# Attention pooling over 512 rows: one leading transfer, the second weight row spread by a matmul, dots behind 12 rows, and the last 8 rows by matmuls on token-major x

## The chip, the cores and the metric

The kernel runs on all 8 cores of one Trainium2 chip, each with 64 of the 512 rows and no exchange between them. The time is that of one execution on the device, in microseconds, taken from the slowest core. Lower is better.

## The reference

Each row has 200 tokens of 128 features, one candidate vector and a mask. A small network gives each token a score, and the row's output is the softmax-weighted sum of its tokens.

```python
att_input = jnp.concatenate([transformer_out, cand_exp, transformer_out * cand_exp], axis=-1)
h = att_input @ W1 + b1                      # W1 is (384, 128)
h = jnp.where(h >= 0, h, a * h)
scores = (h @ W2 + b2)[..., 0]
scores = jnp.where(mask, scores, -jnp.inf)
weights = jax.nn.softmax(scores, axis=-1)
return jnp.einsum('bt,btd->bd', weights, transformer_out)
```

## The kernel before

W1 is cut in three: `w1a` for x, `w1b` for the candidate, `w1c` for their product. For one row the first and third part fold into one matrix, `w_eff = w1a + w1c * cand`, and the second into a bias. `leaky(h)` is written as `a*h + (1-a)*relu(h)`; the linear part is a dot product of x with a vector `x_weights`, and the other a dot product of `relu` with `w2`.

x lies feature-major in SBUF: 128 features on the partitions, and per row 200 tokens. Four rows are a quad, and eight rows (two quads, called places) a group; the last two groups have one quad only, so there are 9. On a core the work of a group goes like this:

- `w_eff` of each row: by DVE (VectorE, `build_row`, L323) for eight of the quads, by POOL (GpSimd, `build_w`, L207 and L211) for `POOL_QUADS` = 2, 5, 7, 9, 10, 12, 14, 15. DVE reads `w1a` from a PSUM bank (`w1a_ps`, a copy by ACT), except for its first two rows.
- hidden layer: PE (TensorE, L461), a pair of rows into one of three banks; ACT (ScalarE) makes `relu` of it (L250).
- scores: PE adds the dots of x (L483) and of `relu` (L493) into `s_bank`, a quad on the four partition quadrants. `mask_and_max` (DVE, L335) masks and takes the maximum, `exps_of` (ACT, L269) the exponentials and their total.
- `cut` (DVE, L351 `less` and L356 `parts`): splits the exponentials in three bf16 parts. Both instructions have two inputs in SBUF. The last two groups are not cut.
- spread: PE copies each weight row to all 128 partitions (L523, into `w_banks`), and `weighted_sums` (DVE, L343) multiplies by x and sums, one row an instruction.
- at the end the totals are spread (L499), inverted, multiplied, and `y` is stored.

Each engine has its own list of instructions in program order, written by hand, and semaphores order them against each other. What matters here: POOL waits for `x_weights_ready` ahead of quad 5, and for `parts_ready` 1 to 4 (the ends of the cuts) ahead of its later work. The `w1a` copy in PSUM shares its bank with the spreads, so spread 0 waits for all of DVE's builds:

```python
if k == 0 and r == 0 and g == QUAD - 1:
    pe.wait_ge(built, len(DVE_QUADS) * QUAD)
```

The loads go on two queues. SP's: `first` (w1c and the candidates), 12 chunks of x and most of the mask. ACT's: `w1a`, `second` (w2's row on all partitions and small fields), `third` (w1b, b1, `row_at`) and the first masks.

## Time and profile before

| | us |
|---|---|
| median of 3 runs (58.34 to 60.53) | 59.6 |
| the profiled execution | 58.75 |
| its span, slowest core (core 3) | 57.0 |
| spans of the 8 cores | 55.1 to 57.0 |

The span runs from the first to the last instruction of a core; the execution's own time has 1.75 us more around it. Busy time in the span: PE 49.3 us (87%), DVE 40.0 (70%), ACT 32.4 (57%), POOL 21.5 (38%). A share like this is a mean over a start in which the transfers come in, a loop, and a tail, so each is read by itself.

### The profile page before, as it was taken

The numbers are of one execution on the slowest core, as the hardware profiler recorded it, in microseconds if no ns is written. First come the engines' busy times: TensorE is split into PE (matmuls) and PEld (weight loads), VectorE is DVE, ScalarE is ACT, GpSimd is POOL, SyncE is SP. The second block draws the span as 40 slices with busy tenths as digits, with TensorE's granted clock in tenths as the row PEclk, the third lists the DMA queues.
The fourth block names the chain that finished last, engine by engine and source line by source line (L and its number), as shares of the span: only waits on it lengthen the run. The fifth ranks groups of instructions, "written<-read, shape, count | busy, mean of one in ns | idle before, by whom it ended". The sixth has DMA issues, their size and how long they took to land.

```text
span 57.0 us, 1409 instructions; the slowest of 8 cores (55.1 to 57.0 us)
## 1 busy us (share of the span) xinstructions
PE 49.3 (87%) x476; PEld 33.5 (59%) x476; DVE 40.0 (70%) x210; ACT 32.4 (57%) x100; POOL 21.5 (38%) x25
## 2 busy tenths in 40 slices
PE   0997899999999799999999999999979996778400
PEld 0331849676599359759957956965946563226200
DVE  2049899746079769587867947948976958659950
ACT  0190600599879907964992992996693755651000
POOL 6109739999901990393095089400000000000000
PEclk9999999999999999999999999999999999999975
DMA  0695899999999999994000000000000000000001
GB/s 0 167 142 93 254 278 271 342 292 325 340 328 306 351 356 344 308 321 183 25 12 0 0 0 0 0 0 12 0 0 0 0 0 6 0 0 0 12 0 23
DMA packets 2743, 7.25 MB, mean 127 GB/s; under 512 B 560, under 2 KB 1456, under 8 KB 2736
## 3 DMA queue, kind: packets, MB, share of 16 engines
q1 hardware_dynamic: 2160, 6.86, 39.1%
q10 hardware_dynamic: 576, 0.29, 3.1%
q8 instruction: 4, 0.07, 0.5%
q14 instruction: 3, 0.02, 0.1%
HBM read 7.12 MB, written 0.03 MB: 126 GB/s over the span
## 4 chain that ended last, share of the span: by engine, by line
PE 57%; DVE 29%; DMA 5%; issue 4%; ACT 1%; DVEq 0%
PE h_bank L461 34%; DVE product L343 12%; PE s_bank L483 9%; DVE w_eff L323 8%; PE s_bank L493 6%; DMA w1a<-w1a_in 5%; PE w_banks L523 4%; DVE neg_score L335 2%; DVE parts L356 2%; PE h_bank L534 2%; DVE less L351 2%; ACT exps L269 1%; PE w_banks L499 1%; DVE inv_total L421 1%; PE w_banks L542 1%
## 5 line engine op out<-in xcount | busy, mean ns | idle before, releaser
L461 PE MATMUL h_bank<-x,w_eff 128*128 128x200 f32 x128 | 26.7, 356 | 0.7 <-DVE w_eff L323 0.6
L461 PEld LDWEIGHTS h_bank<-x,w_eff 128*128 128x128 f32 x128 | 22.3, 198 | 5.4 <-issue 3.2
L250 ACT ACTIVATE relu<-h_bank,bias 128x200 f32<-128x200 f32 x64 | 22.2, 432 | 2.4 <-PE h_bank L461 2.4
L343 DVE CUSTOM_DVE_ANT_0 product<-w_banks,x 128x200 f32<-128x200 f32 x60 | 18.2, 361 | 4.5 <-PE w_banks L523 4.5
L207 POOL TENSOR_TENSOR w_eff<-first 128x512 f32<-128x512 f32 x8 | 8.3, 1042 | 8.7 <-DVE parts L356 4.6
L211 POOL TENSOR_TENSOR w_eff<-w_eff,w1a 128x512 f32<-128x512 f32 x8 | 10.2, 1280 | 0.6
L269 ACT ACTIVATE exps<-neg_score,neg_max 128x200 f32<-128x200 f32 x9 | 4.2, 461 | 8.3 <-DVE neg_max L335 8.3
L323 DVE SCALAR_TENSOR_TENSOR w_eff<-first,w_banks 128x128 f32<-128x128 f32 x30 | 8.2, 341 | 0.0
L483 PE MATMUL s_bank<-x,x_weights 128*6 128x200 f32 x120 | 6.8, 334 | 0.0
L493 PE MATMUL s_bank<-relu,relu_weights 128*6 128x200 f32 x120 | 6.7, 333 | 0.0
L534 PE MATMUL h_bank<-zeros 128*128 128x512 bf16 x12 | 5.5, 632 | 1.3 <-POOL zeros L220 1.3
L335 DVE CUSTOM_DVE_ANT_0 neg_score<-s_bank,mask_add 128x200 f32<-128x200 f32 x8 | 2.9, 365 | 4.0 <-PE s_bank L493 2.7
L343 DVE DVE_READ_ACCUMULATOR2_ANT weighted<- 128x1 f32 x64 | 5.3, 83 | 0.0
L493 PEld LDWEIGHTS s_bank<-relu,relu_weights 128*6 128x6 f32 x120 | 3.2, 88 | 1.9 <-issue 0.2
L259 ACT ACTIVATE mask_add<-mask_add,row_const 128x200 f32<-128x200 f32 x9 | 4.1, 460 | 0.0
L523 PE MATMUL w_banks<-parts,ones_at 6*128 6x200 bf16 x56 | 3.0, 252 | 1.2 <-DVE parts L356 0.8
L216 POOL TENSOR_SCALAR mask_add<-mask 128x400 f32<-128x400 uint8 (+2 forms) x3 | 2.1, 692 | 4.9 <-DVE parts L356 4.9
L534 PEld LDWEIGHTS h_bank<-zeros 128*128 128x128 bf16 x12 | 1.6, 144 | 3.7 <-issue 2.4
L483 PEld LDWEIGHTS s_bank<-x,x_weights 128*6 128x6 f32 x120 | 2.3, 86 | 2.4 <-issue 1.3
L351 DVE SCALAR_TENSOR_TENSOR less<-exps,second 128x200 f32<-128x200 bf16 x7 | 3.0, 424 | 0.6 <-ACT exps L269 0.6
L356 DVE SCALAR_TENSOR_TENSOR parts<-less,second 128x200 f32<-128x200 bf16 x7 | 3.0, 427 | 0.2
L523 PEld LDWEIGHTS w_banks<-parts,ones_at 6*128 6x128 bf16 x56 | 1.0, 92 | 3.3 <-DVE parts L356 1.5
(49 smaller groups left out, 23.7 us busy)
## 6 DMA issues: line engine op xcount, KB each, us to landing
x<-x_in SPq DMA_DIRECT2D x5, 800.0 KB, 14.9
x<-x_in SPq DMA_DIRECT2D x5, 400.0 KB, 9.8
x<-x_in SPq DMA_DIRECT2D x2, 200.0 KB, 5.5
mask<-mask_in SPq DMA_DIRECT2D x1, 175.0 KB, 9.4
third<-third_in ACTq DMA_DIRECT2D x1, 96.5 KB, 6.5
first<-first_in SPq DMA_DIRECT2D x1, 96.0 KB, 2.6
second<-second_in ACTq DMA_DIRECT2D x1, 74.0 KB, 4.8
w1a<-w1a_in ACTq DMA_DIRECT2D x1, 64.0 KB, 2.8
```

Source lines behind the costliest of these rows:

```text
L207: nc.gpsimd.tensor_tensor(w_eff[:, rows, :], of("w1c").unsqueeze(1).to_broadcast([P, QUAD, H]), of("cand")[:, rows].unsqueeze(2).to_broadc ...
L211: nc.gpsimd.tensor_tensor(w_eff[:, rows, :], w_eff[:, rows, :], w1a[:, :].unsqueeze(1).to_broadcast([P, QUAD, H]), ALU.add).then_inc(pool_ ...
L250: done = nc.scalar.activation(relu[:, row, :], h_bank[pair % H_BANKS][:, i * TOKENS:(i + 1) * TOKENS], ACT.Relu, bias=bias[:, row:row + 1])
L269: nc.scalar.activation(exps[:, k % 2, :], neg_score[:, k % 2, :], ACT.Exp, scale=-1.0, bias=neg_max[:, k % 2:k % 2 + 1], accum_out=totals[ ...
L323: nc.vector.scalar_tensor_tensor(w_eff[:, row, :], of("w1c"), of("cand")[:, row:row + 1], w1a_from, ALU.mult, ALU.add).then_inc(built, 1)
L343: done = nc.vector.tensor_tensor_reduce(product[:, (r + (k == GROUPS - 1)) * QUAD + g, :], spread_at(k, g, r), x[:, row, :], scale=1.0, sc ...
L351: nc.vector.scalar_tensor_tensor(less[:, :], upper_halves(whole), of("less_high"), whole, ALU.mult, ALU.add).then_inc(less_ready, 1)
L461: done = nc.tensor.matmul(h_bank[pair % H_BANKS][:, i * TOKENS:(i + 1) * TOKENS], w_eff[:, row, :], x[:, row, :], start=True, stop=True)
L483: nc.tensor.matmul(scores(k, g), x_weights[:, row, :], x[:, row, :], start=(r == 0), stop=False)
L493: done = nc.tensor.matmul(scores(k, g), relu_weights[:, r, :], relu[:, row_of(k, r, g), :], start=False, stop=(r == n - 1))
L523: nc.tensor.matmul(spread_at(k, g, r), ones[at, r, :], weights[at], start=True, stop=True).then_inc(spread, 1)
L534: nc.tensor.matmul(h_bank[1][:, :], zeros[:, 0:P], zeros[:, 0:512], start=True, stop=True)
```

## The change

- **One leading transfer.** `lead` holds w1a, w1c, the candidates, w1b, the small fields and the first four rows of x (1269 words on each partition); x itself is now a part of that tile. DVE, POOL, ACT and PE all wait for it alone (`x_loaded[0]`). POOL's first build no longer waits for ACT's copy of `w1a`. `third` keeps `row_at` and a small matrix.
- **w2's row** comes as 512 bytes; a matmul with ones spreads it into PSUM, and the two dot products for `x_weights` read it there.
- **The order at the start.** PE does 12 warm-up matmuls with none later, the w2 row, the bias, all of quads 0, 1 and 2, then the dots of group 0.
- **DVE's builds.** Quads 8, 11 and 13 move behind cuts 1, 2 and 3 and read `w1a` from SBUF; spread 0 waits for the builds of quads 0, 1, 3, 4 and 6 only.
- **The last group.** There are 8 groups of eight rows. The last group is not cut or spread: two matmuls turn its exponentials so that tokens lie on the partitions, ACT copies them out, and 16 matmuls sum over tokens with `last_x`, a second copy of these 8 rows with tokens on the partitions (800 KB more to load, at the end of SP's queue). ACT scales by the inverse of the total and stores the result in two transfers.

```diff
-GROUP_QUADS = [2, 2, 2, 2, 2, 2, 2, 1, 1]
-GROUPS = len(GROUP_QUADS)
-GROUP_START = [sum(GROUP_QUADS[:k]) for k in range(GROUPS)]
-FULL_GROUPS, SHORT_GROUPS = 7, 2
-FULL_ROWS = FULL_GROUPS * PLACES * QUAD
-CUT_GROUPS = 7
+GROUPS = QUADS // PLACES
+LAST = GROUPS - 1
+GROUP_ROWS = PLACES * QUAD
+OUT_ROWS = LAST * GROUP_ROWS
...
-X_CHUNKS = [2, 2, 4, 4, 4, 4, 8, 8, 8, 8, 8, 4]
+X_CHUNKS = [4, 4, 4, 4, 4, 8, 8, 8, 8, 8, 4]
 X_STARTS = [sum(X_CHUNKS[:i]) for i in range(len(X_CHUNKS))]
-MASK_WITH = 5
...
-WARM_UPS = 9
-FILLS = 3
+WARM_UPS = 12
...
+BANK_QUADS = [0, 1, 3, 4, 6]
+LATE_QUADS = [8, 11, 13]
...
-FIRST = {"w1c": H, "cand": ROWS}
-SECOND = {"w2_row": H, "w2": 1, "a": 1, "b2": 1, "less_high": 1, "less_middle": 1, "part_0": 1, "place": PLACES,
+FIRST = {"w1a": H, "w1c": H, "cand": ROWS}
+SECOND = {"w1b": H, "w2": 1, "a": 1, "b1": 1, "b2": 1, "less_high": 1, "less_middle": 1, "part_0": 1, "place": PLACES,
           "place_of_column": PLACES * USED}
-THIRD = {"w1b": H, "b1": 1, "row_at": ROWS}
...
+THIRD = {"row_at": ROWS, "column_of": GROUP_ROWS * PLACES}
...
-            sp.dma_start(first[:, :], first_in).then_inc(first_loaded, 16)
+            ahead = LEAD_COLS + X_CHUNKS[0] * TOKENS
+            sp.dma_start(lead[:, 0:ahead], lead_in).then_inc(x_loaded[0], 16)
             for i, n in enumerate(X_CHUNKS):
+                if i == 0:
+                    continue
                 rows = slice(X_STARTS[i], X_STARTS[i] + n)
-                at = slice(X_STARTS[i] * P * TOKENS, (X_STARTS[i] + n) * P * TOKENS)
+                at = slice((X_STARTS[i] - X_CHUNKS[0]) * P * TOKENS, (X_STARTS[i] - X_CHUNKS[0] + n) * P * TOKENS)
                 sp.dma_start(x[:, rows, :], x_in[at].rearrange("(p n t) -> p n t", p=P, t=TOKENS)
                              ).then_inc(x_loaded[i], 16)
                 if i == MASK_WITH:
                     sp.dma_start(mask[:, EARLY_MASKS:, :], mask_in[:, EARLY_MASKS:, :]).then_inc(late_masks_loaded, 16)
+            sp.dma_start(last_x[:, :, :, :], last_x_in).then_inc(last_x_loaded, 16)
...
-            pool.wait_ge(first_loaded, 16)
-            pool.wait_ge(w1a_copied, 1)
+            pool.wait_ge(x_loaded[0], 16)
...
-            act.dma_start(w1a[:, :], w1a_in).then_inc(w1a_loaded, 16)
-            act.dma_start(second[:, :], second_in).then_inc(second_loaded, 16)
+            act.dma_start(w2_row[:, :], w2_in).then_inc(w2_loaded, 16)
             act.dma_start(third[:, :], third_in).then_inc(third_loaded, 16)
             act.dma_start(mask[:, 0:EARLY_MASKS, :], mask_in[:, 0:EARLY_MASKS, :]).then_inc(masks_loaded, 16)
-            act.wait_ge(w1a_loaded, 16)
-            nc.scalar.copy(w1a_ps, w1a[:, :]).then_inc(w1a_copied, 1)
-            act.wait_ge(second_loaded, 16)
+            act.wait_ge(x_loaded[0], 16)
...
+            act.wait_ge(bias_summed, 1)
+            nc.scalar.activation(bias[:, :], bias_ps, ACT.Identity, bias=of("b1")).then_inc(bias_ready, 1)
...
+            act.wait_ge(bias_ready, 1)
+            nc.scalar.activation(lin_bias[:, :], bias[:, :], ACT.Copy, scale=w2_lin[:, :]).then_inc(lin_bias_ready, 1)
...
-            act.wait_ge(third_loaded, 16)
-            act.wait_ge(bias_summed, 1)
-            nc.scalar.activation(bias[:, :], bias_ps, ACT.Identity, bias=of("b1")).then_inc(bias_ready, 1)
-            act.wait_ge(bias_ready, 1)
-            nc.scalar.activation(lin_bias[:, :], bias[:, :], ACT.Copy, scale=w2_lin[:, :]).then_inc(lin_bias_ready, 1)
-            relus(0)
-            for pair in range(1, 4):
+            for pair in range(6):
                 relus(pair)
...
-            for k in range(FULL_GROUPS - 1):
+            for k in range(LAST - 1):
                 exps_of(k)
                 relus(4 * k + 6)
                 mask_for(k + 1)
                 relus(4 * k + 7)
                 relus(4 * k + 8)
...
                 relus(4 * k + 9)
-            mask_for(7)
-            exps_of(6)
+            mask_for(LAST)
+            exps_of(LAST - 1)
             relus(30)
-            mask_for(8)
             relus(31)
-            exps_of(7)
-            exps_of(8)
+            exps_of(LAST)
+            act.wait_ge(last_turned, 2)
+            nc.scalar.copy(last_weights[:, :, :, :, :], last_weights_ps).then_inc(last_weights_ready, 1)
+            act.wait_ge(last_inverse_ready, 1)
+            act.wait_ge(last_summed, 1)
+            nc.scalar.activation(last_y[:, :], last_sums_bank[:, 0:D], ACT.Copy, scale=last_inverse[:, :]
+                                 ).then_inc(last_y_ready, 1)
+            act.wait_ge(last_y_ready, 1)
+            for r in range(PLACES):
+                act.dma_start(last_out[r], last_y[r::QUADRANT, :]).then_inc(last_stored, 16)
+            act.wait_ge(last_stored, 16 * PLACES)
...
-                    build_row(row, w1a_ps)
+                    build_row(row, w1a_ps if quad in BANK_QUADS else w1a)
...
-            dve.wait_ge(first_loaded, 16)
-            dve.wait_ge(w1a_loaded, 16)
+            dve.wait_ge(x_loaded[0], 16)
             for row in range(SBUF_ROWS):
-                build_row(row, w1a[:, :])
+                build_row(row, w1a)
             dve.wait_ge(w1a_copied, 1)
             for row in range(SBUF_ROWS, QUAD):
                 build_row(row, w1a_ps)
             build_w(1)
-            dve.wait_ge(second_loaded, 16)
-            for i, part in enumerate((w1a[:, :], of("w1c"))):
-                nc.vector.tensor_tensor_reduce(product[:, i, 0:H], part, of("w2_row"), scale=of("a"), scalar=0.0,
+            dve.wait_ge(w2_spread, 1)
+            for i, part in enumerate((w1a, of("w1c"))):
+                nc.vector.tensor_tensor_reduce(product[:, i, 0:H], w2_ps, part, scale=of("a"), scalar=0.0,
...
+            done.then_inc(x_weights_ready, 1)
             build_w(3)
             build_w(4)
-            build_w(6)
...
-            build_w(8)
             mask_and_max(0)
-            build_w(11)
+            build_w(6)
             cut(0)
-            build_w(13)
             for k in range(5):
                 weighted_sums(k, 0)
                 weighted_sums(k, 1)
...
                 weighted_sums(k, 2)
                 weighted_sums(k, 3)
                 cut(k + 1)
+                if k < len(LATE_QUADS):
+                    build_w(LATE_QUADS[k])
             place_totals(0, TOTALS_GROUPS, 0, TOTALS_ROWS).then_inc(totals_placed, 1)
             for g in range(QUAD - 1):
                 weighted_sums(5, g)
...
             weighted_sums(5, QUAD - 1)
             mask_and_max(6)
             cut(6)
-            mask_and_max(7)
+            place_totals(TOTALS_GROUPS, LAST, TOTALS_ROWS, OUT_ROWS).then_inc(totals_placed, 1)
+            mask_and_max(LAST)
             weighted_sums(6, 0)
             weighted_sums(6, 1)
-            mask_and_max(8)
+            dve.wait_ge(exp_ready, GROUPS)
+            nc.vector.reciprocal(last_inverse[:, :], totals[:, LAST:GROUPS]).then_inc(last_inverse_ready, 1)
             weighted_sums(6, 2)
+            dve.wait_ge(totals_spread, 2)
+            nc.vector.reciprocal(inv_total[:, TOTALS_ROWS:OUT_ROWS], last_totals_ps).then_inc(inverse_ready, 1)
             weighted_sums(6, 3)
-            for g in range(QUAD):
-                weighted_sums(7, g)
-            dve.wait_ge(exp_ready, GROUPS)
-            place_totals(5, FULL_GROUPS, TOTALS_ROWS, FULL_ROWS)
-            place_totals(FULL_GROUPS, GROUPS, FULL_ROWS, ROWS).then_inc(totals_placed, 1)
-            weighted_sums(8, 0)
-            weighted_sums(8, 1)
-            dve.wait_ge(totals_spread, 2)
-            nc.vector.reciprocal(inv_total[:, TOTALS_ROWS:ROWS], last_totals_ps).then_inc(inverse_ready, 1)
-            weighted_sums(8, 2)
-            weighted_sums(8, 3)
             dve.wait_ge(inverse_ready, 1)
-            dve.wait_ge(weights_used, sums_done(GROUPS - 1, QUAD - 1))
+            dve.wait_ge(weights_used, sums_done(LAST - 1, QUAD - 1))
             nc.vector.tensor_tensor(y[:, :], weighted[:, :], inv_total[:, :], ALU.mult).then_inc(y_ready, 1)
...
+            def turn_last_weights():
+                pe.wait_ge(relu_ready, PAIRS)
+                pe.wait_ge(exp_ready, GROUPS)
+                for c in range(2):
+                    nc.tensor.matmul(last_weights_ps[:, c].rearrange("p g r m -> p (g r m)"),
+                                     exps[:, LAST % 2, c * HALF:(c + 1) * HALF], of("column_of"), start=True, stop=True
+                                     ).then_inc(last_turned, 1)
+
+            def last_weighted_sums():
+                pe.wait_ge(last_x_loaded, 16)
+                pe.wait_ge(last_weights_ready, 1)
+                for r in range(PLACES):
+                    for c in range(2):
+                        for g in range(QUAD):
+                            done = nc.tensor.matmul(last_sums_bank[QUADRANT * g:QUADRANT * g + PLACES, 0:D],
+                                                    last_weights[:, c, g, r, :], last_x[:, c, r * QUAD + g, :],
+                                                    start=(r == 0 and c == 0), stop=(r == PLACES - 1 and c == 1))
+                done.then_inc(last_summed, 1)
...
             fill(WARM_UPS)
-            hidden_pair(0)
-            fill(FILLS)
-            hidden_pair(1)
-            pe.wait_ge(third_loaded, 16)
+            pe.wait_ge(ones_filled, 1)
+            pe.wait_ge(w2_loaded, 16)
+            nc.tensor.matmul(w2_ps, all_ones[0:1, :], w2_row[:, :], start=True, stop=True).then_inc(w2_spread, 1)
+            pe.wait_ge(x_loaded[0], 16)
             nc.tensor.matmul(bias_ps, of("w1b"), of("cand"), start=True, stop=True).then_inc(bias_summed, 1)
-            x_dots(0, range(0, 1))
-            hidden_pair(2)
+            hidden(0)
+            hidden(1)
             constants()
-            hidden_pair(3)
-            relu_dots(0, range(0, 1))
             hidden(2)
-            x_dots(0, range(1, 2))
-            relu_dots(0, range(1, 2))
+            x_dots(0)
+            relu_dots(0)
             for k in range(1, 6):
                 hidden(2 * k + 1)
                 hidden(2 * k + 2)
...
                 x_dots(k)
                 relu_dots(k)
             hidden(13)
-            hidden_pair(28)
+            hidden(14)
             spread_weights(5, (totals_ps, slice(0, TOTALS_ROWS)))
-            hidden_pair(29)
             x_dots(6)
             relu_dots(6)
-            hidden_pair(30)
-            x_dots(7)
-            relu_dots(7)
+            hidden(15)
+            x_dots(LAST)
+            relu_dots(LAST)
             spread_weights(6)
-            hidden_pair(31)
-            x_dots(8)
-            relu_dots(8)
-            spread_weights(7)
-            pe.wait_ge(max_ready, GROUPS)
-            spread_weights(8)
             pe.wait_ge(totals_placed, 2)
-            spread_totals(last_totals_ps, slice(TOTALS_ROWS, ROWS))
+            spread_totals(last_totals_ps, slice(TOTALS_ROWS, OUT_ROWS))
+            turn_last_weights()
+            last_weighted_sums()
```

On DVE, in the loop, behind the second cut. `w_eff<-lead` is a build of four rows with both tensors in SBUF; `product` and `weighted` are the weighted sums. Before:

```order
L351 SCALAR_TENSOR_TENSOR less<-exps,second 128x200
L356 SCALAR_TENSOR_TENSOR parts<-less,second 128x200
L343 ISA product,weighted<-w_banks,x 128x200
L343 ISA weighted 128x1
L343 ISA product,weighted<-w_banks,x 128x200
```

After:

```order
L341 SCALAR_TENSOR_TENSOR less<-exps,lead 128x200
L346 SCALAR_TENSOR_TENSOR parts<-less,lead 128x200
L313 SCALAR_TENSOR_TENSOR w_eff<-lead 128x128 x4
L333 ISA product,weighted<-w_banks,lead 128x200
L333 ISA weighted 128x1
L333 ISA product,weighted<-w_banks,lead 128x200
```

Four builds now stand between a cut and the sums that follow it, in three of the periods.

On PE, at the end of the program, from the spread of group 5 on. Before:

```order
L461 MATMUL h_bank<-x,w_eff 128x200 x2
L483 MATMUL s_bank<-x,x_weights 6x200 x4
L493 MATMUL s_bank<-relu,relu_weights 6x200 x4
L523 MATMUL w_banks<-parts,ones_at 128x200 x8
L461 MATMUL h_bank<-x,w_eff 128x200 x2
L483 MATMUL h_bank<-x,x_weights 6x200 x4
L493 MATMUL h_bank<-relu,relu_weights 6x200 x4
L523 MATMUL w_banks<-exps,whole_ones_at 128x200 x4
L523 MATMUL h_bank<-exps,whole_ones_at 128x200 x3
L523 MATMUL s_bank<-exps,whole_ones_at 128x200
L499 MATMUL w_banks<-totals_at,all_ones 128x24
```

After:

```order
L439 MATMUL h_bank<-lead,w_eff 128x200 x4
L459 MATMUL s_bank<-lead,x_weights 6x200 x8
L468 MATMUL s_bank<-relu,relu_weights 6x200 x8
L492 MATMUL w_banks<-parts,ones_at 128x200 x8
L474 MATMUL h_bank<-totals_at,all_ones 128x16
L499 MATMUL h_bank<-third,exps 100x16 x2
L509 MATMUL h_bank<-last_x,last_weights 2x128 x16
```

The two short groups are one, and in place of their eight spreads stand two turning matmuls and sixteen that sum.

## Rows read from the trace of the kernel before

**Rows 1.** The page, part 4: the chain's shares by engine.

```profile
PE 57%; DVE 29%; DMA 5%; issue 4%; ACT 1%; DVEq 0%
```

**Rows 2.** The chain in order of time: start, us, what; one period.

```profile
24.31 0.80 PE s_bank L483 x16
25.11 0.68 PE s_bank L493 x16
25.79 2.90 PE h_bank L461 x16
28.69 0.29 PE w_banks L523 x8
```

**Rows 3.** Stretch sums, one period: window, length, busy PE, PEld, DVE, ACT, POOL.

```profile
24.31:28.98 4.67, 4.67 (x60) 3.55 (x64) 3.52 (x20) 3.46 (x12) 2.35 (x3) 1.00 0.42 156
```

**Rows 4.** Timeline of the start, core 3: start, us, engine, instructions, idle before.

```profile
15.30 0.52 PE L493 MATMUL s_bank<-relu,relu_weights 128*6 128x200 f32 x8
...
19.30 0.11 PEld L523 LDWEIGHTS w_banks<-parts,ones_at 6*128 6x128 bf16 x5 [0.55 <-DVE w_eff L323]
19.57 0.46 PEld L483 LDWEIGHTS s_bank<-x,x_weights 128*6 128x6 f32 x16 [0.17 <-issue]
```

**Rows 5.** DMA issues between 1.95 and 2.05: KB, us to landing.

```profile
x<-x_in SPq DMA_DIRECT2D x1, 200.0 KB, 6.3
```

**Rows 6.** Stretch sums, start; last three numbers: granted clock, DMA share, GB/s.

```profile
2.85:4.30 1.45, 1.45 (x5) 0.47 (x4) 0.68 (x3) 1.32 (x2) 0.00 (x0) 1.00 1.39 140
4.30:5.70 1.40, 1.04 (x3) 0.13 (x1) 1.40 (x6) 0.00 (x0) 1.29 (x2) 1.00 0.52 94
5.70:7.10 1.40, 1.18 (x4) 1.21 (x5) 1.25 (x5) 0.89 (x3) 1.01 (x1) 1.00 0.90 254
```

**Rows 7.** Line 461 from 0 to 12: ns minimum, median, maximum.

```profile
L461 PE MATMUL h_bank<-x,w_eff x12: 332/541/672, 5.9 to 11.5; 128*128 128x200 f32 x12
```

**Rows 8.** Timeline, core 3: the dots for x_weights, and POOL beside them.

```profile
5.45 1.26 POOL L211 TENSOR_TENSOR w_eff<-w_eff,w1a 128x512 f32<-128x512 f32 x1
...
6.01 0.85 DVE L382 CUSTOM_DVE_ANT_0 product<-w1a,second 128x128 f32<-128x128 f32 x1 [0.15 <-DMA second<-second_in]
...
6.79 0.34 DVE L382 CUSTOM_DVE_ANT_0 product<-first,second 128x128 f32<-128x128 f32 x1
```

**Rows 9.** Line 207 on core 0: ns minimum, median, maximum.

```profile
L207 POOL TENSOR_TENSOR w_eff<-first x8: 1038/1044/1180, 4.5 to 33.8; 128x512 f32<-128x512 f32 x8
```

**Rows 10.** Timeline, core 3: POOL after x_weights, and the first cut.

```profile
8.09 1.04 POOL L207 TENSOR_TENSOR w_eff<-first 128x512 f32<-128x512 f32 x1 [1.38 <-DVE x_weights L360]
...
14.40 1.28 POOL L211 TENSOR_TENSOR w_eff<-w_eff,w1a 128x512 f32<-128x512 f32 x1
...
17.32 0.42 DVE L351 SCALAR_TENSOR_TENSOR less<-exps,second 128x200 f32<-128x200 bf16 x1
...
17.78 0.43 DVE L356 SCALAR_TENSOR_TENSOR parts<-less,second 128x200 f32<-128x200 bf16 x1
...
18.30 0.69 POOL L216 TENSOR_SCALAR mask_add<-mask 128x600 f32<-128x600 uint8 x1 [2.62 <-DVE parts L356]
```

**Rows 11.** Timeline of DVE in the loop: its two waits.

```profile
38.38 0.37 DVE L343 CUSTOM_DVE_ANT_0 product<-w_banks,x 128x200 f32<-128x200 f32 x1 [0.78 <-PE w_banks L523]
...
39.95 0.37 DVE L335 CUSTOM_DVE_ANT_0 neg_score<-s_bank,mask_add 128x200 f32<-128x200 f32 x1 [0.33 <-issue]
```

**Rows 12.** Timeline of the tail, core 3.

```profile
42.59 0.39 PE L499 MATMUL w_banks<-totals_at,all_ones 128*128 128x40 f32 x2
...
50.48 0.37 DVE L335 CUSTOM_DVE_ANT_0 neg_score<-h_bank,mask_add 128x200 f32<-128x200 f32 x1 [1.09 <-issue]
...
55.10 0.35 SPq L199 DMA_DIRECT2D out<-y  x1
```

**Rows 13.** The page's DMA issues: the output's store.

```profile
out<-y SPq DMA_DIRECT2D x1, 32.0 KB, 1.5
```

**Rows 14.** Stretch sums, core 4, tail: the granted clock is third from the end.

```profile
52.20:54.20 2.00, 0.62 (x2) 0.50 (x2) 1.64 (x11) 0.00 (x0) 0.00 (x0) 0.50 0.00 0
```

199 lines of the change are left out of this document (92 added, 107 removed).

## The prediction

> **What bounds the kernel now.** I read the page's engine shares first, then the chain of waits, then the loop in it, then both ends. The span is 57.0 us and the execution took 58.75, so 1.75 us lie around it; the other three runs have a median of 59.6 and a lowest of 58.34, so the profiled one lies between them. I sum against 58.75 and name the result on that scale. A measurement of this kernel tells some 2% from no change. The chain is 57% PE and 29% DVE [rows 1]. In the middle it is PE alone: x dots 0.80, relu dots 0.68, eight rows of hidden layer 2.90, spread 0.29, which is 4.67 us per group of eight rows [rows 2]. In one such period PE is busy for all 4.67, DVE for 3.52, ACT for 3.46, POOL for 2.35 [rows 3]. So the loop is PE's. The change leaves its PE work alone, and time can come only from the start and the tail, or be lost if DVE no longer fits into 4.67 us.
>
> **The start: when the lead lands.** The first group's scores are complete at 15.86 and the second group's x dots begin at 19.64; between them PE has 3.2 us of work (2.90 and 0.29), and 0.55 is a wait of spread 0 for DVE's builds of quads 8, 11 and 13 [rows 4]. The lead is 1269 words on 128 partitions, 634.5 KB; ACT's queue keeps 90.5 KB. In the trace the second x transfer landed at 1.6 + 6.3 = 7.9 us [rows 5], with 496 KB on its queue and 284.5 KB on the other, 780 in all. The queues moved 140, 94 and 254 GB/s in the slices from 2.85 to 7.10 [rows 6]. For 725 KB the same pace gives 7.3; the packets are longer (5 KB against 0.8 to 1.6), so I take T = 7.0, with 5.5 as the lower end (all of it at the 254 GB/s of the last slice) and 9.6 as the upper (the landing of the transfer that has more on its queue).
>
> **What PE does from there.** The bias product and the w2 spread are ahead of the builds (0.3 each, hidden by the transfer and DVE's first two rows). PE starts pair 0 at T + 0.75. Rows 4 to 7 have 1125 KB ahead of them where the trace had 1180 for its landing at 9.6 to 9.9, so quad 1 runs from 9.95 to 11.5, the constants 0.2, quad 2 from 11.75 to 13.25, eight x dots 0.80, relu dots 0.68 (the last relus are out at 14.0, hidden). The twelve warm-up matmuls end at 1.3 + 12 x 0.45 = 6.7, ahead of T. PE's first real matmuls took up to 672 ns against 332 later [rows 7]; should pairs 0 and 1 run so again, they end 1.0 later, which the next paragraph's wait covers. Scores at 14.8, 1.06 earlier, and hardly moved by T, since x sets it. The removed wait for three builds is the other part: if parts 0 came in time, PE would reach the second x dots at 14.8 + 2.90 + 0.29 = 18.0, or 1.65 earlier.
>
> **What is late next: POOL against the first cut.** In the trace the first dot product with two inputs in SBUF took 0.85 us, the second 0.34; the first ended as POOL's build ended, 6.71 [rows 8]. On another core POOL's first build, started during DVE's two-input row, took 1.180 instead of 1.04 [rows 9]. So each waits for the other's running instruction. The Trainium skill, "SBUF — State Buffer", section "Who interferes with whom", says the same of a VectorE instruction with two SBUF inputs and a GpSimd instruction that reads SBUF. (The new dots take w2's row from PSUM, so their 0.5 is saved.) The two steps of cut have two SBUF inputs, and before the change POOL was done with quad 9 at 15.68 while the cut began at 17.32 [rows 10]. POOL's quads 5, 7 and 9 hang on x_weights_ready. This moves: after T DVE has eight rows at 0.26 (2.1), the dots (0.7) and x_weights (0.65), so POOL goes on at T + 3.75 = 10.75 instead of 8.09. Three builds at 2.35 and the masks at 0.5 follow: quad 9's two halves end at 17.0 and 18.3. DVE wants the cut at 14.85 + 0.35 for the maximum + 1.1 for quad 6 = 16.3. less waits for the first half (17.35), the second half slips in between (it ends at 18.5), parts are ready at 18.9. Spread 0 at 18.95, x dots at 19.25: **0.4 us earlier** than 19.64 where 1.65 was to be had. For T = 6.0 this becomes 1.4 earlier, at T = 9.6 0.2 to 0.6 later.
>
> **The late builds.** Quads 8, 11 and 13 move behind cut 1, 2 and 3, with both inputs in SBUF. DVE waits there 0.78 us for the next spread, and 0.33 more ahead of the maximum [rows 11]: 1.1 us in a period, and four rows take 1.07 to 1.1 (0.27 each from start to start). They fit, with nothing over; I put 0.1 on them in all. But parts_ready also releases POOL: its build of 2.35 starts 0.09 later, as its masks at 18.30 did behind parts' end at 18.21 [rows 10], in the same place. The trace has no case in which POOL waits while DVE has one two-input row after the other; it has only single handovers. Lower bound: DVE keeps the interface for its four rows and POOL waits 1.0, which costs nothing, since quads 12, 14 and 15 are needed two groups later. Upper bound: POOL gets in after row 0 and again later, 0.85 and 1.07 (its reads) each time. I take the lower end, because DVE is first and its rows follow each other without a gap (0.61 for two), and keep the upper as a rival.
>
> **The tail.** Count from the moment S at which the sixth group's scores are complete, 39.9 in the trace, just ahead of the maximum at 39.95 [rows 11]. Before: DVE idles 1.09 for the last maximum, then does 13 sums and more without a gap; out is issued at S + 15.2, and lands 1.5 later [rows 12, 13]; the span ends at S + 17.1. After: hidden 13 and 14 2.9, spread 5 with its totals 0.9, x and relu dots 1.5: S + 5.35. DVE sums group 5 from S + 3.85, 2.6 us with the reciprocal, so the seventh maximum is at S + 6.8; the sixth exp holds ACT till 7.3, and both last relu pairs come after it, so relu dots 7 wait to S + 8.8 and end at 9.5. Maximum 9.9, exp to 10.5. Then the new chain: two turning matmuls 0.7 (four loads of 0.19, as the totals' matmul of 0.4 for two [rows 12]), copy 0.4, 16 matmuls in 32 passes at 0.04 to 0.05 as the dots 1.5, scaling 0.4: S + 13.5. ACT issues two transfers of 0.45 each, the second lands 1.5 later: S + 15.5, and the span ends at S + 15.9 to 16.0. DVE, with eight rows fewer, ends at S + 12.95 with y, off this chain. Gain 1.1. It is small for a removal of 8 sums and 8 spreads on DVE's path (2.3 us), since turning, copying and a second store take its place. The new operations' prices are the least known: 0.5 less or 1.7 more (all 2.2 us of PE work at half the clock: on one core the granted clock was 0.50 from 52.2 on [rows 14], behind a PE busy only partly).
>
> **Sum.** 58.75 - 0.4 - 1.1 + 0.1 = 57.35, forecast 57.4, 2.3% below.
>
> **Rivals.** (1) *POOL and DVE alternate in the late builds*: slower. Row 0, POOL's first half, rows 1 and 2, its second half, row 3. For it speaks that a handover by instruction is all that the trace shows [rows 8, 9]; against it that DVE's rows leave no gap. Each of the three builds then takes 1.9 us more, of which 0.1 is free, and the third has the masks as well (0.5): 1.8 + 1.8 + 2.3 = 5.9. At the start row 1 would wait too, and the 0.4 shrink to 0.2. 58.75 - 0.2 + 5.9 - 1.1 = **63.3**. The point from which it decides is any hold over 0.1 us, as DVE is then the loop's bound. That page's rule, the interface held for a whole instruction, leads here if a waiting POOL is served at each end of a row. (2) *Only one half gets in per build*: 0.85 - 0.1 three times, 58.75 - 0.4 + 2.3 - 1.1 = **59.6**. (3) *The lead lands early (below 6.2)*: the cut meets no POOL instruction, 1.5 gained at the start: **56.2**. The packets' length speaks for it, the 94 GB/s slice, with queues full, against. (4) *The tail at half clock*: + 1.7, **59.0**.
>
> **Numbers.** Forecast 0.52 (56.5 to 58.4 by T and the tail), rival 1 0.20, rival 2 0.13, rival 3 0.10, rival 4 0.05. The range from 55.9 to 61.0 leaves out rival 1. Below 57.6 (2% under 58.75) lie rival 3 and most of the forecast's case: 0.44. Above 59.9 rival 1 and half of rivals 2 and 4: 0.32. Within 2%: 0.24.
>
> **What would show it.** Lead landing between 6.5 and 7.5; first group's scores at about 14.8; less and parts of group 0 longer than 0.43, ending with a POOL build; the three late builds at 0.27 a row from first to last, POOL's builds there 1 us longer; the loop at 4.67. If a late build's row takes 1 us, rival 1 or 2 holds, and the period is 6 us or more. At the end the last store at 16 us after the sixth group's scores. The forecast is wrong above all if the interface is handed over differently, or if the lead is split over the queues' engines so unevenly that it comes after 8.

## The result, and the profile after

The changed kernel takes **66.5 us** (median of 4 runs, 65.3 to 67.7) beside 59.0 us for the one before (median of 4, 58.3 to 60.5): a ratio of 1.122, 95% interval 1.101 to 1.143. It is 12% slower, not 2.3% faster. Here and below a ratio with an interval is that of the fast runs, and a median that of all runs. The profiled execution took 66.05, with a span of 64.2 us on core 3. I compare it with the profiled one of before (58.75, span 57.0, core 3 too): 7.2 us more in the span.

The page's chain and its costliest groups, which answer to [rows 1], show where to look: PE's share falls from 57% to 46%, and the builds of `w_eff` appear in two forms.

```profile
PE 46%; DVE 23%; DMA 11%; ACT 10%; issue 5%; DVEq 0%; ACTq 0%
L439 PE MATMUL h_bank<-lead,w_eff 128*128 128x200 f32 x128 | 26.3, 355 | 6.7 <-ACT relu L245 4.5
L313 DVE SCALAR_TENSOR_TENSOR w_eff<-lead 128x128 f32<-128x128 f32 x14 | 12.0, 915 | 6.3 <-DMA lead<-lead_in 6.3
L313 DVE SCALAR_TENSOR_TENSOR w_eff<-lead,w_banks 128x128 f32<-128x128 f32 x18 | 4.9, 341 | 0.0
```

The same instruction takes 341 ns a row where w1a comes from PSUM and 915 on average where both inputs are in SBUF: 14 rows, 8.0 us more than at 341. The timeline of core 3 at the first late build (start, us, engine, line, instructions, idle before) answers to the POOL and cut rows of [rows 10]:

```profile
25.03 0.43 DVE L346 SCALAR_TENSOR_TENSOR parts<-less,lead 128x200 f32<-128x200 bf16 x1
25.37 3.01 DVE L313 SCALAR_TENSOR_TENSOR w_eff<-lead 128x128 f32<-128x128 f32 x4
25.53 1.08 POOL L203 TENSOR_TENSOR w_eff<-lead 128x512 f32<-128x512 f32 x1 [1.42 <-DVE parts L346]
26.70 1.28 POOL L207 TENSOR_TENSOR w_eff<-w_eff,lead 128x512 f32<-128x512 f32 x1
29.85 0.46 ACT L261 ACTIVATE exps<-neg_score,neg_max 128x200 f32<-128x200 f32 x1 [2.86 <-DVE neg_max L325]
31.18 0.58 PE L439 MATMUL h_bank<-lead,w_eff 128*128 128x200 f32 x2 [1.30 <-ACT relu L245]
```

Four rows that I put at 1.1 us take 3.01. The trace's single instructions are row 0 at 25.37 (344 ns), row 1 at 25.64 (1130 ns), row 2 at 26.69 (1431 ns), row 3 at 28.04 (339 ns). POOL's two halves run inside rows 1 and 2 and are hardly longer than elsewhere (1.08 for 1.04, 1.28 for 1.28), so each of these rows ends just behind one of them. The delay reaches PE over ACT: the maximum comes late, ACT stands at the exp that waits for it, and the relus queued behind that exp hold PE 1.30 us. The third late build is the longest, as POOL has its last masks ahead of its two halves:

```profile
37.98 3.43 DVE L313 SCALAR_TENSOR_TENSOR w_eff<-lead 128x128 f32<-128x128 f32 x4
38.16 0.73 POOL L212 TENSOR_SCALAR mask_add<-mask 128x600 f32<-128x600 uint8 x1 [3.88 <-DVE parts L346]
```

Its row 1 takes 0.77 us behind the masks, rows 2 and 3 take 1.12 and 1.42 behind the halves. So an instruction of POOL with a single input in SBUF holds a row too.

The chain in order of time (start, us, what) gives the periods that answer to [rows 2]; one x dots of each group is shown:

```profile
0.74 6.78 DMA lead<-lead_in
7.54 2.58 DVE w_eff L313 x2
10.17 4.47 PE h_bank L439 x16
...
21.48 0.79 PE s_bank L459 x15
...
26.16 0.80 PE s_bank L459 x14
...
32.38 0.80 PE s_bank L459 x16
...
38.69 0.79 PE s_bank L459 x16
```

The next one starts at 45.41. The second group's x dots come at 21.48 for 19.64 in [rows 4]: 1.84 later. The period without a late build is 4.68 as before; the three with one are 6.22, 6.31 and 6.72, together 5.24 more than three of 4.67. From the sixth group's scores (46.89) to the end are 17.3 us. Before, the relu dots of the sixth group end at 39.78, which the prediction rounded up to 39.9, and from there to the end are 17.2: 0.1 more now. Sum 1.84 + 5.24 + 0.1 = 7.2.

The start, in two views. The timeline of core 3, as the lead lands and DVE and POOL go at once, and at the first cut:

```profile
7.54 2.57 DVE L313 SCALAR_TENSOR_TENSOR w_eff<-lead 128x128 f32<-128x128 f32 x2 [6.28 <-DMA lead<-lead_in]
7.59 1.04 POOL L203 TENSOR_TENSOR w_eff<-lead 128x512 f32<-128x512 f32 x1 [5.97 <-DMA lead<-lead_in]
8.71 1.26 POOL L207 TENSOR_TENSOR w_eff<-w_eff,lead 128x512 f32<-128x512 f32 x1
...
19.21 0.42 DVE L341 SCALAR_TENSOR_TENSOR less<-exps,lead 128x200 f32<-128x200 bf16 x1
19.30 1.45 POOL L207 TENSOR_TENSOR w_eff<-w_eff,lead 128x512 f32<-128x512 f32 x1
19.66 1.31 DVE L346 SCALAR_TENSOR_TENSOR parts<-less,lead 128x200 f32<-128x200 bf16 x1
...
21.13 0.36 PE L492 MATMUL w_banks<-parts,ones_at 6*128 6x200 bf16 x8 [0.50 <-DVE parts L346]
```

DVE's first two rows take 2.57 us where [rows 8] had 0.85 for one held dot: both are held (1232 and 1417 ns), each by one of POOL's halves. The first cut is held once, by the second half of quad 9. And the stretch sums (window, length, busy PE, PEld, DVE, ACT, POOL, granted clock, DMA share, GB/s), which answer to [rows 6] and [rows 14], show what PE's idle time costs beside itself:

```profile
8.00:10.00 2.00, 0.00 (x0) 0.00 (x0) 2.00 (x2) 0.96 (x5) 1.89 (x2) 0.95 0.97 286
10.00:12.00 2.00, 1.83 (x6) 1.83 (x7) 2.00 (x10) 0.09 (x1) 0.00 (x0) 0.50 0.93 278
12.00:14.00 2.00, 2.00 (x10) 2.00 (x10) 1.88 (x9) 1.40 (x5) 1.02 (x1) 0.69 1.06 326
...
58.00:60.00 2.00, 1.63 (x24) 1.31 (x28) 1.90 (x15) 0.19 (x1) 0.00 (x0) 0.50 0.00 0
60.00:62.00 2.00, 1.02 (x20) 0.40 (x12) 0.00 (x1) 0.37 (x1) 0.00 (x0) 0.50 0.07 14
```

PE has no matmul for 2.17 us ahead of 10.17; within that time the granted clock falls, it is 0.50 from 9.8 to 13.2, and sixteen passes take 4.47 us where core 0, whose lead landed at 5.6, needs 2.99. Cores 1, 3, 5 and 7 have this stretch, the even ones do not.

The timeline of the tail, core 3, which answers to [rows 12]:

```profile
53.17 0.36 DVE L325 CUSTOM_DVE_ANT_0 neg_score<-s_bank,mask_add 128x200 f32<-128x200 f32 x1
...
55.45 0.87 PE L468 MATMUL s_bank<-relu,relu_weights 128*6 128x200 f32 x16 [0.98 <-ACT relu L245]
...
56.84 0.37 DVE L325 CUSTOM_DVE_ANT_0 neg_score<-s_bank,mask_add 128x200 f32<-128x200 f32 x1 [1.65 <-issue]
...
57.95 0.82 PE L499 MATMUL h_bank<-third,exps 128*100 128x16 f32 x4 [1.03 <-ACT exps L261]
58.81 0.19 ACT L299 COPY last_weights<-h_bank 100x32 f32<-100x32 f32 x1 [1.00 <-PE h_bank L499]
59.14 1.89 PE L509 MATMUL h_bank<-last_x,last_weights 100*2 100x128 f32 x32 [0.37 <-ACT last_weights L299]
60.03 0.37 SPq L195 DMA_DIRECT2D out<-y  x1
61.55 1.16 ACTq L306 DMA_DIRECT2D last_out<-last_y  x2
```

### The profile page after: what moved, and what is told of

Same layout as the page of the kernel before. It is cut to its first block, busy times and chain, and to the rows that moved or that the text cites. A ratio compares the mean times of both kernels' runs of the same rounds, so it can differ in the third digit from the quotient of the medians.

```text
span 64.2 us, 1425 instructions; the slowest of 8 cores (60.1 to 64.2 us)
## 1 busy us (share of the span) xinstructions
PE 49.6 (77%) x498; PEld 34.5 (54%) x498; DVE 44.6 (70%) x190; ACT 31.7 (49%) x98; POOL 21.6 (34%) x25
## 4 chain that ended last, share of the span: by engine, by line
PE 46%; DVE 23%; DMA 11%; ACT 10%; issue 5%; DVEq 0%; ACTq 0%
PE h_bank L439 23%; DMA lead<-lead_in 11%; DVE w_eff L313 10%; PE s_bank L459 9%; PE s_bank L468 7%; DVE product L333 7%; ACT relu L245 5%; ACT exps L261 4%; PE w_banks L492 3%; PE h_bank L509 3%; DVE neg_score L325 3%; DVE parts L346 2%; PE h_bank L499 1%; ACT last_y L302 1%; DVE less L341 1%
## 5 line engine op out<-in xcount | busy, mean ns | idle before, releaser
L439 PE MATMUL h_bank<-lead,w_eff 128*128 128x200 f32 x128 | 26.3, 355 | 6.7 <-ACT relu L245 4.5
L439 PEld LDWEIGHTS h_bank<-lead,w_eff 128*128 128x128 f32 x128 | 22.8, 200 | 10.0 <-issue 7.4
L333 DVE CUSTOM_DVE_ANT_0 product<-w_banks,lead 128x200 f32<-128x200 f32 x56 | 17.0, 356 | 2.3 <-PE w_banks L492 2.3
L313 DVE SCALAR_TENSOR_TENSOR w_eff<-lead 128x128 f32<-128x128 f32 x14 | 12.0, 915 | 6.3 <-DMA lead<-lead_in 6.3
L203 POOL TENSOR_TENSOR w_eff<-lead 128x512 f32<-128x512 f32 x8 | 8.4, 1053 | 14.3 <-DMA lead<-lead_in 6.0
L207 POOL TENSOR_TENSOR w_eff<-w_eff,lead 128x512 f32<-128x512 f32 x8 | 10.4, 1295 | 0.6
L459 PE MATMUL s_bank<-lead,x_weights 128*6 128x200 f32 x128 | 6.9, 334 | 0.0
L313 DVE SCALAR_TENSOR_TENSOR w_eff<-lead,w_banks 128x128 f32<-128x128 f32 x18 | 4.9, 341 | 0.0
L346 DVE SCALAR_TENSOR_TENSOR parts<-less,lead 128x200 f32<-128x200 bf16 x7 | 3.9, 553 | 0.2
L341 DVE SCALAR_TENSOR_TENSOR less<-exps,lead 128x200 f32<-128x200 bf16 x7 | 2.9, 421 | 0.6 <-ACT exps L261 0.6
## 6 DMA issues: line engine op xcount, KB each, us to landing
lead<-x_in SPq DMA_DIRECT2D x5, 800.0 KB, 15.1
```

Source lines behind the costliest of these rows:

```text
L203: nc.gpsimd.tensor_tensor(w_eff[:, rows, :], of("w1c").unsqueeze(1).to_broadcast([P, QUAD, H]), of("cand")[:, rows].unsqueeze(2).to_broadc ...
L207: nc.gpsimd.tensor_tensor(w_eff[:, rows, :], w_eff[:, rows, :], w1a.unsqueeze(1).to_broadcast([P, QUAD, H]), ALU.add).then_inc(pool_built, 1)
L313: nc.vector.scalar_tensor_tensor(w_eff[:, row, :], of("w1c"), of("cand")[:, row:row + 1], w1a_from, ALU.mult, ALU.add).then_inc(built, 1)
L333: done = nc.vector.tensor_tensor_reduce(product[:, r * QUAD + g, :], spread_at(g, r), x[:, row, :], scale=1.0, scalar=0.0, op0=ALU.mult, o ...
L346: nc.vector.scalar_tensor_tensor(kept, upper_halves(less[:, :]), of("less_middle"), less[:, :], ALU.mult, ALU.add).then_inc(parts_ready, 1)
L439: done = nc.tensor.matmul(h_bank[pair % H_BANKS][:, i * TOKENS:(i + 1) * TOKENS], w_eff[:, row, :], x[:, row, :], start=True, stop=True)
```

## The experiments

The theory after the result: **handover**. A row with two SBUF inputs and a POOL instruction exclude each other for the whole instruction, and the one that waits is served at the end of each. The rivals: **DVE is full** (a 1.1 us build does not fit into the loop, whoever runs beside it), and **the source is slow** (rows with w1a from SBUF are slow by themselves or because of the DMA writing x). All edits are to the changed kernel unless said otherwise.

**e1: POOL behind the late builds.** The same work on every engine; POOL waits until DVE's four rows are done instead of for parts.

```diff
-            pool.wait_ge(parts_ready, 2)
+            pool.wait_ge(built, 6 * QUAD)
             build_w(12)
-            pool.wait_ge(parts_ready, 3)
+            pool.wait_ge(built, 7 * QUAD)
             build_w(14)
-            pool.wait_ge(parts_ready, 4)
+            pool.wait_ge(built, 8 * QUAD)
```

> The changed kernel, but POOL waits for the late builds of DVE (quads 8, 11, 13) instead of for the cuts ahead of its quads 12, 14 and its last masks; nothing is removed. Theory 'handover' (POOL and DVE pass the shared interface to each other at the end of each instruction, so a four-row build takes 3.0 us instead of 1.1): builds at 0.27 a row, periods back from 6.2, 6.3 and 6.7 us to 4.7, about 5 us less than the changed kernel, ratio to the kernel before about 1.03 to 1.04. Rival 'DVE is full' (3.5 us of work and four more rows do not fit into 4.67 whatever POOL does): periods stay above 5.5, less than 2 us gained. Rival 'the source' (rows read from SBUF, in a tile that transfers still write, are slow by themselves): rows stay above 0.4.

Measured: 61.31 us (6 runs, 60.97 to 62.06) beside 59.33 for the kernel before; that is 5.2 less than the changed one had on its own chip (66.5, beside 59.0). The timeline of one late build of e1, core 3:

```profile
34.62 0.43 DVE L346 SCALAR_TENSOR_TENSOR parts<-less,lead 128x200 f32<-128x200 bf16 x1
34.97 1.14 DVE L313 SCALAR_TENSOR_TENSOR w_eff<-lead 128x128 f32<-128x128 f32 x4
35.41 0.35 PE L492 MATMUL w_banks<-parts,ones_at 6*128 6x200 bf16 x8
```

Four rows in 1.14 us, from the same SBUF source; no late row of any core takes more than 351 ns. The periods have to be read on a core whose clock stays at 1.00 there, as cores 0 to 3 have 0.81 for 11 to 12 us from 16 to 17 on (core 3: 5.58, 4.96, then 4.68). The chain of core 4, x dots of the second to fifth group:

```profile
19.30 0.80 PE s_bank L459 x16
23.98 0.79 PE s_bank L459 x15
28.66 0.80 PE s_bank L459 x16
33.34 0.80 PE s_bank L459 x16
```

That is 4.68 in each period with a late build, and so on cores 4 to 7. Both rivals fall with it: DVE does as much as in the changed kernel and fits, and the source is not slow.

**e2: no late builds.** Quads 8, 11 and 13 are built around the first cut from the PSUM copy, as in the kernel before; the rest is the changed kernel.

```diff
-LATE_QUADS = [8, 11, 13]
+LATE_QUADS = []
...
+            build_w(8)
             mask_and_max(0)
-            build_w(6)
+            build_w(11)
             cut(0)
+            build_w(13)
```

> The changed kernel with quads 8, 11 and 13 built from the PSUM copy where they were before the change (ahead of cut 0, around it, and behind it), spread 0 waiting for all of them. Handover: periods 4.67, second group's x dots about 1 us later than in the changed kernel (DVE's builds end later), net 4 us less than the changed kernel, ratio about 1.05. 'DVE is full' says the same 4.67 periods here, since the builds are gone from the loop; this one and e1 together tell them apart. 'The source' says the same as well.

Measured: 60.92 us (5 runs, 60.68 to 63.21). All periods from the second group on are 4.68 again, but for the first on cores 0 and 1 (6.4 and 6.2), where the clock is at 0.81 and then 0.50; the second group's x dots come at 21.84 on core 3, since spread 0 waits 0.68 for the builds once more. It is worth about as much as e1, as a build has to be somewhere.

**e3: POOL behind DVE's first two rows**, the late builds as changed.

```diff
             pool.wait_ge(x_loaded[0], 16)
+            pool.wait_ge(built, SBUF_ROWS)
             build_w(2)
```

> The changed kernel, but POOL's first build waits until DVE has built its two first rows, which read w1a from SBUF. Late builds unchanged. Handover: these rows take 0.6 us instead of 2.6, PE starts its first pair 2 us earlier, no stretch at half the granted clock behind a long wait; the second group's x dots come 1.5 to 2 us earlier (POOL against the first cut takes the rest), and the total is 1.5 to 2 us less, ratio about 1.09. If x's arrival sets the start, under 0.5 us is gained.

Measured: 64.21 us (4 runs, 63.07 to 64.4). Start and late build of core 3, in one kernel:

```profile
5.55 0.61 DVE L314 SCALAR_TENSOR_TENSOR w_eff<-lead 128x128 f32<-128x128 f32 x2 [4.29 <-DMA lead<-lead_in]
6.31 1.04 POOL L203 TENSOR_TENSOR w_eff<-lead 128x512 f32<-128x512 f32 x1 [4.70 <-DVE w_eff L314]
...
27.89 3.02 DVE L314 SCALAR_TENSOR_TENSOR w_eff<-lead 128x128 f32<-128x128 f32 x4
28.06 1.08 POOL L203 TENSOR_TENSOR w_eff<-lead 128x512 f32<-128x512 f32 x1 [3.87 <-DVE parts L347]
```

Where POOL was moved the rows take 0.61 for two, where it was not, 3.02 for four. Beside the changed kernel's 66.5, from the other chip, the start's share is 2.3 us.

**e4: both edits.**

> e1's and e3's edits together. If the two losses are separate and both due to the handover, the gains add: 6.5 to 7 us less than the changed kernel, ratio to the kernel before 1.00 to 1.01, and what is left is the tail (17.3 us from the sixth group's scores to the end, 17.1 before) and the first cut against POOL.

Measured: 59.30 us (4 runs, 58.59 to 59.72) beside 59.33: the whole loss is gone, by four waits that take no work away. Of all rows with both inputs in SBUF (count, ns minimum, median, maximum) none is held any more:

```profile
L314 DVE SCALAR_TENSOR_TENSOR w_eff<-lead x14: 343/345/351, 7.2 to 34.8; 128x128 f32<-128x128 f32 x14
```

But the gain that the change was to bring did not appear here. Two things were open: the tail, and a granted clock of 0.81 over 11 to 15 us of this profile. The next four kernels start from e4.

**e5: the relus of pair 30 ahead of exp 6** on ACT.

```diff
-            exps_of(LAST - 1)
             relus(30)
+            exps_of(LAST - 1)
             relus(31)
```

> Base: the kernel with both of POOL's waits moved (in the run of it: 59.3 us, relu dots 7 wait 0.99 us for ACT, 1.39 from the sixth maximum to the last relu's start being given to exp 6). One edit: ACT does relus of pair 30 ahead of exp 6 instead of behind it. If the tail is set by ACT's order ('ACT sets relu dots 7'), exp 6 still starts at the maximum, the pair's 0.68 us fall into ACT's idle time ahead of it, relu dots 7 come 0.65 us earlier and everything behind them too: the last store lands 16.6 us after the sixth group's scores instead of 17.2, the time falls by 0.6, to about 58.7. If instead DVE's sums set the end ('y sets the end'), the store of y is the last to land and the time stays at 59.3 within 0.2.

**e6: the second store of last_out issued by SP.**

```diff
-            for r in range(PLACES):
-                act.dma_start(last_out[r], last_y[r::QUADRANT, :]).then_inc(last_stored, 16)
+            act.dma_start(last_out[0], last_y[0::QUADRANT, :]).then_inc(last_stored, 16)
...
+            sp.wait_ge(last_y_ready, 1)
+            sp.dma_start(last_out[1], last_y[1::QUADRANT, :]).then_inc(last_stored, 16)
```

> Same base. One edit: of the two stores of last_out, which ACT issues one behind the other (0.58 us each), the second is issued by SP. If the last landing follows the second issue, the end comes 0.5 us earlier (58.8). If the landing of a small store is set by its own length and both go out beside each other already, the time stays at 59.3.

**e7: matmuls on zeros in the tail's idle times.**

```diff
             x_dots(LAST)
+            pe.wait_ge(relu_ready, PAIRS - 2)
+            fill(4, h_bank[2])
             relu_dots(LAST)
...
+            fill(4, h_bank[2])
             turn_last_weights()
+            fill(2, s_bank)
```

> Same base. One edit: ten matmuls on zeros stand in PE's idle times of the tail (four ahead of relu dots 7, four ahead of the two turning matmuls, two ahead of the last sums). In the base the granted clock falls to 0.50 at 49 to 52 us, after PE was busy for one half of 48 to 52, and the 32 passes of the last sums take 1.89 us. If the idle times let the clock fall, the filled kernel keeps 1.00 to the end, the last sums take 1.2 to 1.4 us, the turning matmuls 0.5, and the time falls by 0.5 to 0.9, to 58.4 to 58.8. If the clock falls anyway, the fills at 0.43 us each are longer than the idle times they stand in and the time rises by 0.5 or more.

**e8: `WARM_UPS = 16`.**

> Same base. One edit: 16 matmuls on zeros instead of 12 ahead of the first real one. On cores on which the lead lands after 6.4 us, PE idled 1 us or more ahead of its first product in the changed kernel and ran its first 3.4 us of hidden layer at granted clock 0.50, sixteen passes in 4.66 us instead of 2.99. If that idle time lets the clock fall, those stretches vanish (2.99 everywhere) and the slowest core gains up to 1.2 us at the first group's scores; the time falls by 0 to 1.0, to 58.3 to 59.3, since on cores with an early lead four more matmuls end at 7.5 to 8 and cost up to 1. If the clock falls for another reason, the half-clock stretches stay and the time is 59.3 or more.

Measured, on another chip: 62.15, 61.72, 62.38 and 62.33 us, where the kernel before takes 58.02 (ratios 1.072, 1.074 and 1.069 for e5, e7 and e8, each interval within 1.060 to 1.084). All four expected sizes are lost under something else. In the profiles of all four every core has granted clock 0.81 from 11 or 12 us to 53 or later; a full period is 5.57 us instead of 4.68. These runs therefore have no common base at full clock, and say little of their own edits. What they do say: in e7 the fall to 0.50 comes at 57.8 to 59.8 us, on core 7 not at all, where e5 has 53.5 to 55.0, e6 53.4 to 57.9 and e8 54.1 to 56.8. The 32 passes of the last sums take 1.23 us on all eight cores of e7 and 1.23 to 1.89 in e6, so filling PE's idle time does put off the last step down; but relu dots 7 start 4.9 us after relu dots 6 where e6 has 4.06, since the fills run at 0.30 us each. In e5 two cores of one execution had mean clock 0.98 and 0.96, and spans of 53.5 and 53.2 where the others had 58.3 to 60.4. From these two cores I estimate the mended kernel at full clock at some 2 us below the kernel before (spans of 55.1 to 56.5 on that chip); no execution had all its cores there.

**e9: the tail alone.** Start and early builds of the kernel before (its separate transfers, nine and three warm-up matmuls, its order of the first group), the changed tail.

> The kernel before with the changed tail alone: the weights and x come in separate transfers as before (only w2's row is spread by the matmul), the first group's order and the early builds of quads 8, 11 and 13 are those of before, and the last eight rows go by matmuls on token-major x. No late build, no POOL instruction beside DVE's first rows. My prediction's tail gives a gain of 1.1 us. In the changed kernel I measured 17.3 us from the sixth group's scores to the end where the kernel before has 17.1. If the tail is worth what the changed kernel shows, the time is that of the kernel before or 0.2 more (1.000 to 1.005); if the 1.1 were right and only spoiled by the rest, 0.98. A second question goes with it: four kernels with the one leading transfer and POOL held back from DVE's first rows ran nearly all their cores at granted clock 0.81 from 11 to 12 us on, on a chip where the kernel before stayed at 1.00. If the new start brings this ('the start sets the clock off'), this kernel stays at 1.00 as the one before does. If the tail, the bigger load or the lower number of idle stretches later brings it, it shows 0.81 here too, and 62 us.

**e10: the same with pair 30's relus ahead of exp 6.**

> As the one with the tail alone, and in addition ACT does the relus of pair 30 ahead of exp 6 instead of behind. Relu dots 7 waited 0.99 us for ACT. If ACT's order sets relu dots 7, this is 0.6 us faster than the tail alone, about 1% below the kernel before; if DVE's sums and the store of y set the end, it is the same as the tail alone within 0.2.

**e11: e4's file again. e12: e4 with `WARM_UPS = 6`.**

> The kernel with both POOL waits moved, once more, as the base for this chip: the same file as in its first run (59.30 us, 1.000 of the kernel before on that chip, with granted clock 0.81 for 11 to 15 us of the profiled run). If the clock's fall to 0.81 is a matter of the kernel, it comes again here and the time is 59 to 62.3, depending on how long it lasts; if it was a matter of those two chips, the clock stays at 1.00 and the time is 2.0 to 2.5 us below the kernel before, as on the cores that escaped it (53.2 to 53.5 us of span against 55.4).

> The kernel with both POOL waits moved, with 6 matmuls on zeros instead of 12, so that PE stands idle from about 4 us until the lead lands. With 12 and with 16 PE has no idle time from 1.3 us on, on most cores, until the clock falls to 0.81 at 11 to 12 us; the kernel before has 0.4 to 1.1 us of it between 4 and 8 us. If an unbroken PE from the first warm-up is what ends in 0.81, it vanishes or shortens here: time 1 to 2 us below the run with 12 beside it. If the load of all engines from 8 us on brings it, it stays, and the first products may run at half clock on top: 1 to 2 us above.

Measured, on the chip of e1 to e4, with 59.38 for the kernel before: 59.70, 59.48, 58.33 and 59.95 us. So e4's file came out at 1.000 of the kernel before once and at 0.982 now: there is a gain of 0 to 2%, not settled by these runs. From the sixth group's scores to the end e9 has 16.2 us on core 0 (40.45 to 56.64; 15.7 to 16.9 over all cores), e10 15.2 (40.38 to 55.6), the changed kernel 17.3 on core 3, the kernel before 17.2. So the forecast 15.9 to 16.0 was the right size for the tail alone, and ACT's order is worth its 0.6 and what the clock adds. The last sums show the second part; e9, e10 and the changed kernel (above) differ in nothing but the clock there. The timeline of e9, core 0:

```profile
52.01 1.50 PE L525 MATMUL h_bank<-last_x,last_weights 100*2 100x128 f32 x32 [0.37 <-ACT last_weights L310]
```

And of e10, core 0:

```profile
51.38 1.05 PE L525 MATMUL h_bank<-last_x,last_weights 100*2 100x128 f32 x32 [0.37 <-ACT last_weights L310]
```

1.05, 1.50 and 1.89 us as the fall to 0.50 comes after, within or before them. e9 gains nothing in all, since the sixth group's scores are complete 0.8 later on its latest core than in the profile of before (40.58 for 39.78 on core 3); which part of its start does that was not separated. e12 speaks against the idea that an unbroken PE at the start leads to 0.81: with idle time there the stretch is still 12.7 to 15.2 us long, and 1.6 us are lost. Three of its cores have a half-clock stretch from 7.6 to 11.0 as well, so the two causes of that loss are not apart.

**e13: the changed kernel again. e14: e4 with the edits of e5 and e6. e15: e14 with seven of e7's fills. e16: e9 with all three tail edits.**

> The changed kernel itself, unaltered, beside the three below and on their chip. The kernels that mend its handovers ran at granted clock 0.81 for 7 to 15 us of the span on one chip and for 42 us on another, where the changed kernel's profile had 1.00 between its start and its end. If the clock falls because PE and the others are kept busier ('the fuller kernel is throttled'), this one has no or little of it here, its mean clocks lie at 0.92 to 0.98 and its time is 66.5 again, 1.12 of the kernel before. If the clock is the chip's, it shows 0.81 as the others do, and 67 to 70 us.

> The kernel with both POOL waits moved, and two edits in the tail: ACT does the relus of pair 30 ahead of exp 6, and SP issues the second store of last_out. The first gave 1.2 us less from the sixth group's scores to the end in a profile, 15.2 against 16.1 to 16.4. The second saves an issue of 0.58 us if the last landing follows the last issue. If both hold here, 14.8 to 15.5 us from the sixth group's scores to the end instead of 17.3, and 57.0 to 58.0 us of time on a chip on which the clock stays up for two thirds of the span; 60 to 61 on one where it is 0.81 throughout.

> As the one above, and seven matmuls on zeros in the tail's idle times of PE (two ahead of relu dots 7, four ahead of the turning ones, one ahead of the last sums). In the run with ten of them the last half-clock stretch began 4 to 5 us later, at 57.8 to 60.1 us instead of 53.5 to 55. If the half clock is what makes the last sums take 1.89 us instead of 1.05 and the turning ones 0.82 instead of 0.50 on some cores, this is 0.3 to 1.1 faster than the one above on the slowest core. If the fills get in the way of what they stand ahead of, it is 0.2 to 0.8 slower.

> The start and the early builds of the kernel before, with the changed tail and the three edits of the tail above. The tail alone had 59.7 against 59.4 us of the kernel before, since its second group's x dots came 0.3 us later and more on a core with its clock down; its relus-between version 59.5. If the start of before is kinder to the clock, it wins over the version with the one leading transfer where the clock is at 0.81 throughout, by 2 us or more; if not, it stays 0.5 to 1 behind it.

Measured, on the chip of e5 to e8, with 58.38 for the kernel before: 67.26 (ratio 1.153, 1.140 to 1.166), 61.74, 61.40 (1.056, 1.044 to 1.069) and **57.89** us. The changed kernel stays at 1.00 in its profile but for the half-clock stretches (in one other execution here, and in one of its first four, two cores had a mean of 0.83), e14 and e15 are at 0.81 for 41 to 48 us, e16 is at 1.00 to the end on all cores but for one stretch on core 7. In it the tail takes 15 us on every core, and the half clock begins only behind the last sums. The fills show once more in e15 beside e14: the last sums take 1.23 us on all eight cores, in e14 1.23 to 1.89; in the time (61.40 and 61.74, with runs from 61.0 to 62.2) no difference is clear.

**e17: the one leading transfer, POOL behind the first two rows, early builds, tail of e16. e18: e16 again, more rounds.** e17 and e18 differ in the start alone.

> The one leading transfer with POOL held back from DVE's first rows, the early builds of the kernel before, and the tail as in e16. It differs from e16 in the start alone, and from e15 in the builds alone. On the chip where e15 ran at 0.81 over 45 us, e16 stayed at 1.00. If the leading transfer's start sets the clock off (all eight first rows and PE in one go, without an idle stretch), this one is at 0.81 as e15 was, mean clocks 0.82 to 0.85, 61 us or more. If the late builds do (DVE with nothing over in the loop), it stays at 0.95 to 1.00 and takes 57.5 to 58.5 us.

> The file of e16 once more with more rounds, for an interval: 57.89 us there (four runs) beside 58.38 of the kernel before (seven), 0.992. If that is a gain it comes again, at 0.985 to 0.995; if it was chance, 0.998 or more. On the chip whose kernel before has mean clocks of 0.92 on one die, both may be 1 us higher.

Measured, on a third chip: e17 63.73 us (4 runs; ratio 1.098, 1.091 to 1.106), e18 57.61 (12 runs, 57.12 to 58.73) beside 58.00 (17 runs): **0.995, 0.991 to 0.999**. Stretch sums of core 4 (window, length, busy PE, PEld, DVE, ACT, POOL, granted clock, DMA share, GB/s), of e17:

```profile
5.00:8.00 3.00, 3.00 (x11) 1.59 (x10) 1.99 (x8) 0.81 (x4) 1.14 (x2) 1.00 0.86 205
8.00:11.00 3.00, 3.00 (x20) 3.00 (x19) 2.89 (x14) 3.00 (x11) 2.54 (x3) 1.00 0.92 286
11.00:14.00 3.00, 3.00 (x40) 1.79 (x39) 2.97 (x13) 2.46 (x7) 2.92 (x4) 0.85 1.02 338
```

And of e18:

```profile
5.00:8.00 3.00, 3.00 (x9) 2.05 (x9) 2.70 (x13) 0.45 (x2) 2.30 (x2) 1.00 0.96 258
8.00:11.00 3.00, 3.00 (x19) 2.22 (x18) 3.00 (x13) 0.69 (x4) 2.31 (x2) 1.00 0.99 298
11.00:14.00 3.00, 2.76 (x22) 2.08 (x21) 1.69 (x7) 3.00 (x11) 1.28 (x2) 1.00 1.00 324
```

On this chip the start brings the clock down, without any late build. It is shown that it does; which of its properties does is not. Ahead of the fall at 11.6 all engines run at once in e17 (ACT 3.00 of 3.00 in 8 to 11 where e18 has 0.69), and PE itself is as busy in both, with 20 matmul passes for 19; the 40 for 22 of the next stretch come mostly behind the fall. The leading transfer alone does not do it either: the changed kernel has it, with its first rows held, and shows no 0.81 in either of its profiles. On the chip of e1 to e4 the line is less sharp: e1 and e2, with held first rows, have 0.81 for 11 to 12 us on four cores and for 5 to 6 us on two.

e18 is the only version whose interval lies below the kernel before, by half a per cent, which is well under the 2% by which the prediction wanted to tell a change from none. Its tail gives more than that (14.9 to 15.1 us on every core for 17.2), but its second group's x dots come at 19.1 to 20.0 us where the profile of before has 17.7 to 19.6. A variant of the start with w1a's copy in the scores' PSUM bank, so that no early row reads two SBUF inputs, was not tried, because that bank is written by PE at the time.

## Why the prediction was wrong

*What bounds the kernel now* held: PE sets the loop, and it stays at 4.68 wherever DVE is in time.

*The late builds* is the step that failed, by 5.1 us (5.24 measured, 0.1 put on them) of the 8.7 between 57.35 and 66.05: "I take the lower end, because DVE is first and its rows follow each other without a gap". In these builds, where POOL starts 0.16 us behind DVE, being first gives one row. The next is held from its start to the end of POOL's instruction (1130 and 1431 ns for 344), while POOL's is lengthened by 0.04 there (by 0.17 once, behind less at the first cut): whoever waits gets the next turn, and DVE, whose turns are a quarter as long, loses. Rival 1 had the two holds in each build and their price (1.9 us; 3.01 less 1.1 is 1.9) and the 0.5 more of the third, which the masks add, but not the order: it put rows 1 and 2 between POOL's halves, and only row 1 stands there. Its 5.9 is measured as 5.24, and its 63.3 was too low by the start and the tail. "Its rows leave no gap" was no evidence, as in the trace no POOL instruction wanted the interface at that moment. e1 shows it with nothing but POOL's three waits moved.

*The start: when the lead lands*: 7.5 on the slowest core for T = 7.0, within the bounds; between 4.8 and 7.3 on the others. The next step missed: DVE's first two rows, by which "PE starts pair 0 at T + 0.75", were put at 0.6 and take 2.57. I had put POOL's hold on row 1 into rival 1 at 0.2; both rows are held, as both engines are released by the same landing within 0.05 us. That costs 1.96, and the idle PE then ran its first passes at granted clock 0.50 for another 1.5. I had given the slow first matmuls 1.0 and covered it with a wait which no longer covered it. Scores at 17.7 for 14.8.

*What is late next* was right in kind: POOL's quad 9 meets the first cut. It holds parts (1.31 for 0.43) and not less as well, and PE waits 0.50 for it, which is the smaller part of the 1.84. The sum ahead of it has a slip: 2.1, 0.7 and 0.65 are 3.45, and the prediction has T + 3.75. It mattered little, as POOL went on at 12.98, 5.4 behind the landing, mainly since the first rows were held.

*The tail*: gain forecast 1.1, measured a loss of 0.1; e9, the tail alone, has the forecast gain on core 0 (16.2 us). Relu dots 7 start at S + 8.6 for 8.8, y is off the chain, the issue of a store is 0.58 for 0.45. One term that was mis-sized is the clock: "the new operations' prices" were put at 1.5 us for the last sums and 0.7 for the turning matmuls. They take 1.89 and 0.82 on core 3 at half the clock, 0.5 more together, and 1.05 and 0.49 on core 0 of e10 at full clock, below the forecast. The other stands ahead of the last maximum, which starts at S + 9.95 where the sum has 9.5. Of that, 0.37 is not in e9: from the start of relu dots 7 to the maximum are 1.39 to 1.40 us on all eight cores of the changed kernel and 1.02 to 1.03 on all eight of e9, with the same instructions. Its cause stays open.

The Trainium skill, "SBUF — State Buffer", section "Who interferes with whom", says that issue order decides who blocks. The rows agree where the starts lie clearly apart (row 0 is 0.16 us ahead of POOL and is not held, less is 0.09 ahead at the first cut and POOL is held 0.17). At the start they do not: DVE's first row is recorded 0.05 us ahead of POOL's and is the one held (1232 ns). For a chain of short rows beside a long instruction they show that the short one pays at each of its own ends (1130 and 1431 ns).

## What to carry to other kernels

When an instruction that is moved reads two SBUF inputs on DVE, look at which POOL instruction is released by the same event, and let POOL wait for the end of the whole chain of rows, not for the event ahead of it: here three such waits were worth 5 us. A lower bound that needs a rule of precedence which no row shows is not a middle value. And a kernel that keeps all engines busier from the start can lose to its clock what it wins in waits: look at the granted clock of the first long stretch on more than one chip before calling a gain a gain.

## What the runs showed of the hardware

- A DVE row with two SBUF inputs and a POOL instruction that reads SBUF are served alternately, by whole instructions: 344 ns rows become 1130 and 1431 ns, POOL's 1.04 and 1.28 us become 1.08 and 1.28. One input of POOL's is enough: behind its masks (0.73 us) a row takes 773 ns. From a start at the same time (0.05 us apart) DVE's first row is held as well (1232 ns).
- A granted clock of 0.81, neither of the two levels, over 7 to 49 us on every core of e3 to e8, e11, e12, e14, e15 and e17, which all have the leading transfer and unheld first rows, on three chips. A period is then 5.57 us instead of 4.68. It is not theirs alone: on the chip of e1 to e4 also e1 has it (11 to 12 us, four cores), e2 (5 to 6 us, two cores), and e9 and e10 with the start of before (3 to 5 us, two cores). The kernel before and the changed kernel have none in their profiles, nor have e16 and e18. On two of the chips the mean clocks of the kernel before were 0.95 to 0.98; on the one of e1 to e4 they were mostly 0.91 to 0.95 on cores 0 to 3. No trace of that kernel was kept there, but it was probably touched too, and the 1.000 of e4 and the 0.982 of e11 then compare two kernels below full clock. The Trainium skill, "TensorE: Matmul & The Clock Gate", section "Seeing it yourself", tells of a current limiter that takes a die to 13/16 when three of its cores run dense matmuls. The value agrees (0.8125 in the traces); that it takes a die does not: in e5 two cores (spans 53.5 and 53.2, mean clocks 0.98 and 0.96) stayed out of it beside two of their die at 58.9 and 59.8, and e18 has all eight cores at 1.00 in the same loop.
- Matmuls on zeros in idle times moved the tail's fall to 0.50 from 52.9 to 57.0 us (e14) to 56.5 to 58.2 on five cores, and on the other three there is none (e15). In e16 it comes at 54.2 or later, behind the last sums on all cores that have it; in e10, without fills, at 51.4 to 55.5.
- Two stores of 2 KB issued by two queues end 0.2 to 0.4 us earlier than two issued by one, not the 0.58 of an issue: 2.6 us from the first issue to the end of the span in e10 (52.51 to 55.1 on core 3), 2.3 to 2.4 in e18 (52.27 to 54.7 on core 0).
